# Another order behind the last masks, a tail in single chunks, and a shorter variance

**Trace summary.** The page is one execution under the profiler, slowest core; times in us unless marked ns, Lnnn a source line. Parts: engine busy times, 40 slices in busy tenths (PEclk is TensorE's granted clock), DMA queues, the critical chain, the costliest instruction groups (busy, mean ns, idle before and its releaser), DMA issues.

```text
span 53.2 us, 1267 instructions; the slowest of 8 cores (51.8 to 53.2 us)
## 1 busy us (share of the span) xinstructions
PE 47.3 (89%) x414; PEld 41.1 (77%) x414; DVE 35.7 (67%) x159; ACT 34.9 (66%) x118; POOL 29.4 (55%) x45
## 2 busy tenths in 40 slices
PE   0999996999669999999999999999999999999800
PEld 0999995877358766897988987888778799999600
DVE  0063468793958769959997799984699704885540
ACT  4502329546999999999999989997910964017000
POOL 4925331900679997999994979359540704004210
PEclk9999999999999999999999999999999999999999
DMA  0495799994100000000000000000000000000101
GB/s 0 117 190 121 191 340 324 313 298 158 72 3 0 0 18 0 6 0 0 0 0 0 12 0 0 0 0 0 0 0 0 0 12 0 0 0 0 49 0 49
DMA packets 1573, 3.02 MB, mean 57 GB/s; under 512 B 160, under 2 KB 1056, under 8 KB 1568
## 3 DMA queue, kind: packets, MB, share of 16 engines
q1 hardware_dynamic: 1568, 2.96, 19.3%
HBM read 2.83 MB, written 0.13 MB: 56 GB/s over the span
## 4 chain that ended last, share of the span: by engine, by line
PE 66%; DMA 18%; SPq 3%; POOL 2%; ACT 2%; DVE 1%; issue 1%; DVEq 0%
DMA w_sb<-w_qkv 18%; PE bank L837 13%; PE bank L822 12%; PE bank L806 9%; PE bank L858 8%; PE bank L888 4%; PE bank L894 4%; PE bank L903 3%; PE bank L871 3%; SPq L246 2%; PE bank L776 2%; POOL w_lo L277 2%; ACT w_hi L358 2%; PE bank L778 2%; PE bank L777 2%; PE bank L786 1%
## 5 line engine op out<-in xcount | busy, mean ns | idle before, releaser
L292 POOL TENSOR_TENSOR probs<-probs,inv_total 128x512 f32<-128x512 f32 (+1 forms) x15 | 13.5, 913 | 3.3 <-DVE inv_total L540 3.2
L386 ACT ACTIVATE probs<-probs,neg_max 128x256 f32<-128x256 f32 (+1 forms) x32 | 14.4, 460 | 0.0
L533 DVE CUSTOM_DVE_ANT_0 probs<-bank,mask 128x256 f32<-128x256 f32 (+1 forms) x32 | 9.7, 351 | 0.9 <-PE bank L806 0.8
L822 PE MATMUL bank<-ident,probs 128*128 128x128 f32 x48 | 7.6, 280 | 0.0
L837 PE MATMUL bank<-probsT,v_sb 128*64 128x128 f32 x96 | 7.3, 282 | 0.1
L398 ACT COPY probsT<-bank 128x256 f32<-128x256 f32 x18 | 5.7, 384 | 2.6 <-PE bank L822 2.6
L909 PE MATMUL bank<-ident 128*128 128x128 f32 x24 | 5.3, 406 | 1.4 <-POOL ident L260 1.4
L277 POOL TENSOR_TENSOR w_lo<-w_sb,w_hi 128x128 fp32r<-128x128 f32 (+2 forms) x4 | 2.9, 732 | 6.6 <-ACT w_hi L358 6.6
L386 ACT ACTIVATION_READ_ACCUMULATOR probs<-probs,neg_max 128x1 f32 x32 | 6.5, 202 | 0.0
L837 PEld LDWEIGHTS bank<-probsT,v_sb 128*64 128x64 f32 x96 | 5.2, 136 | 1.5 <-issue 0.9
L358 ACT ACTIVATE w_hi<-w_sb 128x128 fp32r<-128x128 f32 (+2 forms) x8 | 2.9, 412 | 5.1 <-DMA w_sb<-w_qkv 5.1
(11 more groups left out here) (103 smaller groups left out, 100.2 us busy)
## 6 DMA issues: line engine op xcount, KB each, us to landing
w_sb<-w_qkv SPq DMA_DIRECT2D x1, 768.0 KB, 9.8
wo_sb<-w_out SPq DMA_DIRECT2D x1, 512.0 KB, 10.6
wf_sb<-w_ffn SPq DMA_DIRECT2D x1, 512.0 KB, 11.4
w_sb<-w_qkv SPq DMA_DIRECT2D x2, 192.0 KB, 4.1
w_sb<-w_qkv SPq DMA_DIRECT2D x1, 384.0 KB, 5.8
x_sb<-x SPq DMA_DIRECT2D x1, 128.0 KB, 2.2
out<-y SPq DMA_DIRECT2D x2, 64.0 KB, 1.6
col_sb<-columns SPq DMA_DIRECT2D x1, 71.0 KB, 10.9
```

What stands on the lines that cost most here:

```text
L292: nc.gpsimd.tensor_tensor(p_, p_, inv_total[:, s].unsqueeze(2).to_broadcast([P, 2, keys(s)]), ALU.mult).then_inc(probs_ready, 1)
L386: nc.scalar.activation(p_, p_, ACT.Exp, bias=neg_max[:, s, h:h + 1], scale=-1.0, accum_out=total[:, s, h:h + 1]).then_inc(exp_done, 1)
L533: nc.vector.tensor_tensor_reduce(out=probs[:, s, h, 0:k], in0=ps_score[s][h], in1=mask[:, 2 * P - k:], scale=1.0, scalar=MASKED, op0=ALU.a ...
L822: last = nc.tensor.transpose(ps_T[s][:, o:o + P], probs[:, s, h, kt * P:(kt + 1) * P], ident[:])
```

**Starting point.**

| | before |
|---|---|
| time, median of 3 runs | 54.46 us (54.35 to 55.53) |
| time of the profiled execution | 55.13 us |
| span of its slowest core | 53.2 us (cores: 51.8 to 53.2) |
| PE busy | 47.3 us, 89% of the span |
| VectorE busy | 35.7 us, 67% |
| ScalarE busy | 34.9 us, 66% |
| GpSimd busy | 29.4 us, 55% |
| chain that ended last | PE 66%, DMA 18% |

**Computes.**

```python
# x: (8, 256, 128); w_qkv: (128, 16 heads, 192); w_out: (16, 64, 128); w1: (512, 128); w2: (128, 512)
def attn(x):                                    # causal, 16 heads of 64
    q, k, v = split(einsum("bse,ehd->bshd", x, w_qkv), 3)
    probs = softmax(where(tril, q @ k.T / sqrt(64), -big))
    return einsum("bshd,hde->bse", probs @ v, w_out)

def ffn(x):                                     # layer_norm: eps 1e-5, gain and bias
    h = layer_norm(x, ln1_g, ln1_b)
    h = gelu(h @ ternary(w1).T + b1)            # 512 wide
    h = layer_norm(h, ln2_g, ln2_b)
    return h @ ternary(w2).T + b2

x = x + attn(layernorm(x))
x = x + ffn(layernorm(x))
```

**Modification.**

```diff
# PSUM: the last up chunk goes from bank 3 to bank 5, ps_w2 from bank 7 to bank 6
-        ps_up = [[...], [bank[n][:, P:2 * P] for n in (1, 4, 5, 3)]]
+        ps_up = [[...],
+                 [bank[n][:, a * P:(a + 1) * P] for n, a in ((1, 1), (4, 1), (5, 1), (5, 2))]]
-        ps_w2 = bank[7][:, 2 * P:]
+        ps_w2 = bank[6][:, 2 * P:]
# GpSimd
-            nc.gpsimd.memset(gT[:], 1.0).then_inc(zeroed, 1)
+            nc.gpsimd.memset(gT[:, :, :, P:P + 1], 1.0)
+            nc.gpsimd.memset(gT[:, :, :, P + 1:], -1.0).then_inc(zeroed, 1)
...
+            normalise(14)
             ln2_power(0)
-            normalise(14)
# ScalarE
-                    act.wait_ge(up_made, HC if f == 0 else HC + c + 1)
+                    act.wait_ge(up_made, HC if f == 0 else HC + (c + 1 if c < 2 else HC))
...
+            probsT_copy(11)
             exponential(14, 0)
-            probsT_copy(11)
# VectorE
-                dve.wait_ge(w2_summed, 1)
+                dve.wait_ge(w2_summed, 4)
...
             def ln3(f):
                 dve.wait_ge(gram_made, HC * (f + 1))
-                sums = ps_gram[f][:, P:P + 1]
-                nc.vector.tensor_scalar(sum_sq[:, f:f + 1], sums, sums, -LN_EPS * HID * HID, ALU.mult, ALU.add)
-                nc.vector.tensor_tensor_reduce(out=diagonal[:, f], in0=ps_gram[f][:, 0:P], in1=ident[:], scale=1.0,
-                                               scalar=0.0, op0=ALU.mult, op1=ALU.add,
-                                               accum_out=sq_sum[:, f:f + 1]).then_inc(sq_ready, 1)
+                nc.vector.tensor_scalar(sum_sq[:, f:f + 1], ps_gram[f][:, P:P + 1], ps_gram[f][:, P + 1:P + 2],
+                                        LN_EPS * HID * HID, ALU.mult, ALU.add).then_inc(sq_ready, 1)
                 dve.wait_ge(sq_ready, f + 1)
-                nc.vector.scalar_tensor_tensor(out=var3[:, f:f + 1], in0=sq_sum[:, f:f + 1], scalar=float(HID),
-                                               in1=sum_sq[:, f:f + 1], op0=ALU.mult,
-                                               op1=ALU.subtract).then_inc(var3_ready, 1)
-                nc.vector.tensor_scalar(neg_mean[:, f:f + 1], sums, -1.0 / HID, None, ALU.mult).then_inc(mean_ready, 1)
+                nc.vector.tensor_tensor_reduce(out=diagonal[:, f], in0=ps_gram[f][:, 0:P], in1=ident[:], scale=float(HID),
+                                               scalar=sum_sq[:, f:f + 1], op0=ALU.mult, op1=ALU.add,
+                                               accum_out=var3[:, f:f + 1]).then_inc(var3_ready, 1)
+                nc.vector.tensor_scalar(neg_mean[:, f:f + 1], ps_gram[f][:, P + 1:P + 2], 1.0 / HID, None,
+                                        ALU.mult).then_inc(mean_ready, 1)
...
+            invert(11)
             out_copies(6)
             ternary_minus(0)
-            invert(11)
             invert(12)
             ternary_plus(0)
+            invert(13)
             out_copies(8)
-            invert(13)
...
+            affine_h(1)
             residual(0)
-            affine_h(1)
+            ln3(0)
             residual(1)
-            ln3(0)
# TensorE: w2_sums is four calls, waits for the probsT copies instead of h0T;
# the last up chunk no longer waits for x_bias, down 0 waits for the rows of w2
-                pe.wait_ge(h0_ready, 1)
+                pe.wait_ge(probsT_ready, key_tiles(STEPS - 1))
...
             project_out(5)
+            project_out(6)
+            transpose_probs(10)
+            transpose_probs(11)
             weigh_values(8)
             weigh_values(9)
-            transpose_probs(10)
-            transpose_probs(11)
-            project_out(6)
             project_out(7)
-            project_out(8)
+            transpose_probs(12)
             weigh_values(10)
             weigh_values(11)
-            transpose_probs(12)
             transpose_probs(13)
+            project_out(8)
             project_out(9)
+            transpose_probs(14)
             project_out(10)
-            transpose_probs(14)
             weigh_values(12)
             weigh_values(13)
             weigh_values(14)
-            project_out(11)
             transpose_probs(15)
             transpose_h(0)
+            project_out(11)
             project_out(12)
...
-            w2_sums()
-            gram(0, (0, 1, 2))
-            gram(0, (3,))
-            transpose_h(1)
-            down(0, range(HC))
-            up(1, range(HC))
-            gram(1, range(HC))
-            down(1, range(HC))
+            w2_sums(0, 0)
+            w2_sums(0, 1)
+            w2_sums(1, 0)
+            w2_sums(1, 1)
+            gram(0, (0,))
+            gram(0, (1,))
+            transpose_h(1)
+            gram(0, (2,))
+            gram(0, (3,))
+            down(0, (0,))
+            down(0, (1,))
+            up(1, (0,))
+            up(1, (1,))
+            up(1, (2,))
+            up(1, (3,))
+            down(0, (2,))
+            down(0, (3,))
+            gram(1, (0,))
...
+            down(1, (3,))
```

More of the change, by code:

```diff
@@ L119, in build_block @@
         sum_sq = sb("sum_sq", [P, QT])
-        sq_sum = sb("sq_sum", [P, QT])
         diagonal = sb("diagonal", [P, QT, P])
@@ L155, in build_block @@
         ps_hT = [bank[7][:, P:2 * P], bank[5][:, 0:P]]
-        ps_up = [[bank[2][:, c * P:(c + 1) * P] for c in range(HC)], [bank[n][:, P:2 * P] for n in (1, 4, 5, 3)]]
+        ps_up = [[bank[2][:, c * P:(c + 1) * P] for c in range(HC)],
+                 [bank[n][:, a * P:(a + 1) * P] for n, a in ((1, 1), (4, 1), (5, 1), (5, 2))]]
         ps_gram = [bank[0][:, 0:P + 2], bank[2][:, 0:P + 2]]
@@ L406, in gelu @@
                 for c in range(HC):
-                    act.wait_ge(up_made, HC if f == 0 else HC + c + 1)
+                    act.wait_ge(up_made, HC if f == 0 else HC + (c + 1 if c < 2 else HC))
                     nc.scalar.activation(gT[:, f, c, 0:P], ps_up[f][c], ACT.Gelu,
                                          bias=b1[:, c:c + 1]).then_inc(gelu_done, 1)
-            for n in range(2):
-                for c in range(2):
-                    w_high(n, c)
+            w_high(0, 0)
+            w_high(0, 1)
+            w_high(1, 0)
+            w_high(1, 1)
             qk_high(0)
@@ L504, in _, with xT_high, xT_low @@
                                         ALU.subtract, ALU.mult).then_inc(x_normed, 1)
-            q_low(0)
-            for j in range(QT):
+            def xT_high(j):
                 dve.wait_ge(xT_made, j + 1)
                 nc.vector.tensor_copy(xT_hi[:, j * P:(j + 1) * P], ps_xT[j]).then_inc(xT_half, 1)
-            for j in range(QT):
+            def xT_low(j):
                 dve.wait_ge(xT_half, j + 1)
@@ L512, in _ @@
                                         ALU.subtract).then_inc(xT_ready, 1)
-            q_low(1)
             def qk_low(p):
@@ L528, in mask_and_max @@
             def mask_and_max(s):
+                if s == 0:
+                    dve.wait_ge(consts, 2)
                 dve.wait_ge(scores_made, s + 1 if s < 2 else s + 2 - s % 2)
@@ L672, in output @@
                                                in1=x_bias[:, f], op0=ALU.mult, op1=ALU.add).then_inc(y_ready, 1)
+            q_low(0)
+            xT_high(0)
+            xT_high(1)
+            xT_low(0)
+            xT_low(1)
+            q_low(1)
             qk_low(0)
             q_low(2)
-            dve.wait_ge(consts, 2)
             qk_low(1)
@@ L863, in weight_totals, with w2_sums @@
                 nc.tensor.matmul(ps_abs, ones[:], abs_sum[:], start=True, stop=True).then_inc(abs_total, 1)
-            def w2_sums():
+            def w2_sums(n, half):
                 pe.wait_ge(tern_ready[1], 1)
                 pe.wait_ge(gain_ready, 1)
-                pe.wait_ge(h0_ready, 1)
[L869 to L872, removed]
+                pe.wait_ge(probsT_ready, key_tiles(STEPS - 1))
+                for c in range(half * HC // 2, (half + 1) * HC // 2):
+                    last = nc.tensor.matmul(ps_w2[:, n * E:(n + 1) * E], gc2[:, n, c:c + 1].to_broadcast([P, P]),
+                                            tern[:, 1, c * P:(c + 1) * P], start=c == 0, stop=c == HC - 1)
                 last.then_inc(w2_summed, 1)
@@ L885, in up @@
                 for c in chunks:
-                    if (f, c) == (1, HC - 1):
-                        pe.wait_ge(x_bias_ready, 2)
                     nc.tensor.matmul(ps_up[f][c], tern[:, 0, c * P:(c + 1) * P], h0T[:, f],
@@ L899, in down @@
                 pe.wait_ge(gelu_done, HC * (f + 1))
-                if f == 1:
+                if f == 0:
+                    pe.wait_ge(rows_ready, 1)
+                else:
                     pe.wait_ge(x_bias_ready, 1)
@@ L998, in _ @@
             project_out(15)
-            w2_sums()
-            gram(0, (0, 1, 2))
-            gram(0, (3,))
-            transpose_h(1)
-            down(0, range(HC))
-            up(1, range(HC))
-            gram(1, range(HC))
-            down(1, range(HC))
+            w2_sums(0, 0)
```

(11 more changed lines are left out.)

**Outcome.** Faster: a run takes 1.4% less time than it did.

| | before | after |
|---|---|---|
| time, median of 8 runs | 54.82 us (54.35 to 55.53) | 53.90 us (53.66 to 54.16) |
| ratio after to before, 95% interval | | 0.9863 [0.9825, 0.9901] |
| span of the slowest core in the profile | 53.2 us | 52.0 us |
| PE busy, VectorE busy in it | 47.3, 35.7 us | 46.3, 35.7 us |

The kernel became faster by 1.4%: 0.0137 x 54.82 = 0.75 us, with an interval of 0.54 to 0.96 us. The ratio compares fast runs alone, so it is not the quotient of the two medians, which take in every run. The median of after is 53.90 us where 53.85 was predicted.

A forecast was written before the change was run, and what follows sets the result against it. The prediction took TensorE to bound the kernel where the change acts, with time only in gaps between its matmuls. Terms 0.45 + 0.14, about 0.6 us, took 54.46 to 53.85 us, range 53.2 to 54.6 us.

The forecast's parts named there:

- That TensorE bounds the kernel and only its gaps can shrink: From 31 us to the last down chunk: almost only matmuls and transposes, none removed, so time comes only from gaps.
- 0.4 to 0.5 us between 34 and 42 us: Between the last scores and the first up chunks: these chunks move earlier by this much, 0.45 us in the sum.
- VectorE's late copy about 0.5 us earlier: Ahead of the first up chunks: pairs of transposes finish earlier, so this copy begins near 38.3 instead of 38.80 us.
- That this comes from the reciprocal of step 11 and ScalarE's copy being written earlier: Between 34 and 42 us: reciprocal ahead of an outT copy, ScalarE's copy ahead of an exponential, each about 0.4 us.
- That h0T, the input of the first up chunks, releases them: Behind the late copy: VectorE runs without a gap to h0T at 41.44 us, which releases the first up chunks.
- 0.14 us in the tail from the second Gram's wait for its Gelus: Second half: Gelus run under two down chunks, so the second Gram, 1.05 us against 0.91, loses its wait.
- Nothing from the variance and the memsets: Tail and idle stretch: variance one operation shorter feeds r3, which was not last, about 0; small memsets 0.
- The strongest way to slower: In-order queues: outT copy held for step 13's exponential, or second half's variance by first half's output; 0.4 us more, 54.9 us.
- The predicted sum of 0.6 us: Whole kernel: 0.45 us before the first up chunks plus 0.14 us in the tail, about 0.6 us.

**Why the prediction came out right, and which of its steps did not.**

The main cause: TensorE, which sets the end from the last scores on, waits less, since its list was reordered together with the lists that feed it. Before, it stood ahead of the weighing of steps 12 to 14 until VectorE had copied the transposed probabilities of steps 12 and 13 (the late copy below); after, that copy has ended 0.28 us before the weighing starts. The two transposes of step 14 and the twelve matmuls of this weighing took, with the gap between them, 0.33 + 0.05 + 0.94 = 1.32 us of the chain before and 0.22 + 0.81 = 1.03 us after, where the two matmuls of a projection fill the gap; this is about 0.29 us of the gain. The reorder as a whole shortened the stretch from the last scores to the first up chunk from 9.87 to 9.50 us on every core, 0.37 of the 0.52 us that the traces show; the other 0.15 us lie in the tail, from the first Gram chunk to the last output operation, where the Gelus of the second half now run under two down chunks.

- **That TensorE bounds the kernel and only its gaps can shrink: right.** From the last scores to the last down chunk the chain is TensorE's before and after, and no matmul was removed.
- **0.4 to 0.5 us between 34 and 42 us: right in direction, a little too large.** The term was 0.45 us; the stretch from the last scores to up, where it lies, gained 0.37 us. Its inner step, VectorE's late copy about 0.5 us earlier, measured 0.31 us.
- **That this comes from the reciprocal of step 11 and ScalarE's copy being written earlier: this step failed.** It took the idle time of GpSimd for what holds the late copy. With TensorE's old list and all new orders of the other engines, that copy started 6.43 us after the last scores, against 6.46 us before: on every core within 0.05 us behind TensorE's own transposes of steps 12 and 13, which stand late in the old list. So the stretch was 9.79 us, a gain of only 0.08 us, and TensorE still stood, with 0.32 us idle, before the weighing that needs the copy. With TensorE's new list and the other engines' old orders it was 10.41 us, 0.54 us worse than before, because TensorE then reached the transposes of steps 11, 13 and 14 before GpSimd had normalised them. Together they gained 0.37 us. The new list of TensorE pulls the transposes forward and puts projections into the time of the copies; the earlier reciprocal makes that possible. Under the new list the reciprocal of step 11 is worth 0.55 us (10.05 us with it alone put back) and the three other moves 0.36 us (9.86 us with those put back). The prediction named the half that feeds and not the half that uses it; that its term came near the measured size all the same is partly luck.
- **That h0T, the input of the first up chunks, releases them: failed.** h0T ended at 41.44 + 0.41 = 41.85 us before, and the chain passes from the last weighing on TensorE (41.78, 0.44 us) straight to the up chunks at 42.22; after, h0T ended at 40.68 and the last weighing (40.80, 0.37 us) again stands directly before up at 41.16 us. TensorE's own work set the start of up both times.
- **0.14 us in the tail from the second Gram's wait for its Gelus: right.** The Gram went from 1.05 to 0.90 us in the chain and the tail from 5.32 to 5.17. With the two down chunks taken out from between up and Gram, the tail became 5.48 us. That is more than before, 0.31 instead of 0.15 us, because the last two up chunks now share a bank and the third and fourth Gelu wait for all four chunks (1.30 us for the four Gelus instead of 1.14). So the interleaved down chunks hide a wait of which the change itself had made half. The earlier transpose of the second half stayed in place in that run, so the tail's gain is not its doing.
- **Nothing from the variance and the memsets: right in the sum, wrong in the picture.** With the old variance and the old memset both stretches stayed the same to 0.01 us. But the variance of fewer operations is not shorter at all, 0.70 us against 0.71 us from its first operation to the power: the second operation now waits for the result of the first, its scalar, and starts 0.26 us behind it instead of 0.14, and takes 0.35 instead of 0.28 us.
- **The strongest way to slower (VectorE held by step 13's exponential, or by the first half's output): did not happen, but was near.** VectorE did wait 0.22 us for that exponential, and then 0.60 us more for TensorE at the outT copy, so the first wait cost nothing. The first half's y ran from 47.87 to 48.22 us, and the second half's variance started at 48.21, 0.03 us behind the end of its Gram.

The predicted time is close partly by luck too: it was counted down by 0.6 us from 54.46 us, the median of three runs, and eight runs of the same kernel gave 54.82. The predicted sum of 0.6 us stands beside 0.52 us in the traces and 0.75 us (0.54 to 0.96) in the times. The traces don't show the 0.2 us between the last two. It would have to lie before the last scores, where the cores differ by up to 1.3 us within one execution. The kernel with the old variance, equal to the kernel after in both stretches, timed at 0.9943 [0.9895, 0.9990], a gain of 0.31 us; so the times seem to scatter by some tenths of a us around what the stretches say. Whether anything real is left in that part stays open.

**What to carry to other kernels.**

Before a producer is moved ahead, look at what its consumer was really held by: here the late copy started 0.03 to 0.05 us behind TensorE's own transposes, so feeding those earlier, without reordering TensorE, moved the copy by 0.03 us. When several engines work through fixed lists, one list's reorder has a price that depends on the others: here one half was worth 0.08 us, the other half -0.54 us, and both together 0.37 us. So such an order is tried and undone as a whole, and a cheap operation that feeds a chain across three engines (a reciprocal of 0.15 us) is written ahead of work that nobody waits for. When the engine that sets the end must wait for a short dependent chain, put ready work of another half into that place, and count the new waits that the banks for it bring.

**What the runs showed of the hardware that was not expected.**

- Fewer VectorE operations did not make a shorter dependent chain: the variance of two operations took 0.70 us from its first operation to the power that uses it, the one of three 0.71 us. The second operation that takes the first one's result as its scalar, behind a semaphore for it, started 0.26 us after the first; the one that neither takes it nor waits started after 0.14 us, with the first taking 0.22 us in both.
- Each time TensorE leaves the weighing of the values (tiles of 128 x 64 in the profile) for a full-array operation, its weight loads show 0.17 us of idle time with no other engine as its cause: five times between 33.9 and 42.2 us before, five times between 33.2 and 41.1 us after. The Trainium skill, page "TensorEngine Tiling (Array Packing)", section "Key Properties", says that a change of the tiling mode drains TensorE; the trace agrees as far as it goes, with 0.17 us a time, but no run here changed the tile shape, so that the shape is the cause is not shown. The change kept the number of these places, so it neither paid nor saved there.
